# Scaling ahead of the sums in VectorE's step of a four-engine pipeline

## What was changed

In VectorE's program of a step, the block of "norm" moves from between the statistics of `y` and those of `z` to the head of the step, ahead of the sum, the skip and both statistics. No instruction is added or removed, and the other engines' programs stay as they are.

```diff
@@ -1594,6 +1594,21 @@
                 if q.s == ET // 2 + 3:
                     dve.wait_ge(newd_got, 16 * ET)
                     V.tensor_scalar(newd_edge[:], newd_i[:], float(-N), 0.0, ALU.add, ALU.max).then_inc(setup_dve, 1)
+                if q.norm is not None:
+                    k = q.norm
+                    dve.wait_ge(c_nm, k // 2 + 1)
+                    b, at0 = k // 2 % 2, R * (k % 2)
+                    if k >= EG:
+                        n = k - EG
+                        ge(dve, c_t3, n - 2)
+                        ge(dve, c_xst[n % 3], 16 * (n // 3))
+                        to = xC3[n % 3]
+                    else:
+                        to = X[:, k * R:k * R + R, :]
+                    for r in range(R):
+                        last = V.tensor_scalar(to[:, r, :], y2[k % 4][:, r, :], rn[:, b, 0, at0 + r:at0 + r + 1],
+                                               rn[:, b, 1, at0 + r:at0 + r + 1], ALU.mult, ALU.add)
+                    last.then_inc(c_xc, 1)
                 if q.sum is not None:
                     k = q.sum
                     rows = X[:, k * R:k * R + R, :] if k < EG else xin6[(k - EG) % 6]
@@ -1611,21 +1626,6 @@
                     dve.wait_ge(c_y, k + 1)
                     at0 = R * (k % 2)
                     rows_stats(st[:, k // 2 % 2, at0:at0 + R, :], lambda r: y2[k % 4][:, r, :], c_st1)
-                if q.norm is not None:
...
-                    last.then_inc(c_xc, 1)
                 if q.skip is not None:
                     k, n = q.skip, q.skip - EG
                     dve.wait_ge(c_z, n + 1)
```

## The computation

```python
x = layernorm(x + L0(x, ...))
x = layernorm(x + L1(edge_index, x))
# third layer
agg = segment_sum(x[src], dst)
h = (1 + eps) * x + agg
h = h @ W1.T + b1
h = (h - mean(h, axis=0)) * rsqrt(var(h, axis=0) + BN_EPS) * gamma + beta
h = relu(relu(h) @ W2.T + b2)
x = layernorm(x + (x + h))            # "sum", its statistics, "norm"
# fourth layer, for nodes without an edge
x = layernorm(x + x @ Wskip + bskip)  # "skip", its statistics, "out"
# nodes with an edge get attention over their edges on top (a later stage)
```

## Baseline

| | value |
|---|---|
| median of 3 runs | 2803.38 us |
| the profiled execution's own time | 2804.76 us |
| its span | 2802.5 us |
| TensorE matmul busy | 2262.2 us (81%) |
| VectorE busy | 2135.2 us (76%) |
| GpSimd busy | 2109.2 us (75%) |
| ScalarE busy | 1785.0 us (64%) |
| mean granted TensorE clock | 0.918 |
| first and last scaling instruction of the second pipeline (line 1626) | 1862.4 and 2407 us from the start |

### One profiled run, no edit

One profiled execution on the slowest core, in us unless ns is written; L12 is line 12 of the kernel. 1 busy time (PEld: TensorE's weight loads), 2 busy tenths in 40 slices (PEclk: granted clock), 3 DMA queues, 4 the chain that ended last, 5 costly groups with the idle time before them and its releaser, 6 DMA issues. The chain is left out here.

```text
span 2802.5 us, 46205 instructions
## 1 busy us (share of the span) xinstructions
PE 2262.2 (81%) x12335; PEld 1598.5 (57%) x12335; DVE 2135.2 (76%) x7999; ACT 1785.0 (64%) x3624; POOL 2109.2 (75%) x1659
## 2 busy tenths in 40 slices
PE   2999999999999999988971465666998889487874
PEld 1767667676666666766751454533666666344442
DVE  3777777777777777888863699957899999488886
ACT  2788887887777777544531477743788888433331
POOL 5899999989999998577782587758757773457775
PEclk9999999999999999999985688878999999787786
DMA  3434332222222211133337666625456664201110
GB/s 72 93 103 115 108 96 87 80 65 62 63 62 63 62 59 51 35 40 40 45 39 222 205 195 200 182 82 162 154 180 201 199 198 168 80 23 34 35 37 24
DMA packets 289688, 281.61 MB, mean 100 GB/s; under 512 B 52607, under 2 KB 201455, under 8 KB 289450
## 3 DMA queue, kind: packets, MB, share of 16 engines
q1 hardware_dynamic: 246249, 234.17, 27.2%
q0 software_dynamic: 43200, 44.70, 8.3%
HBM read 137.89 MB, written 142.34 MB: 100 GB/s over the span
## 5 line engine op out<-in xcount | busy, mean ns | idle before, releaser
L621 POOL TENSOR_TENSOR rn<-chv,mhalf 128x4 f32<-128x4 f32 (+2 forms) x368 | 738.7, 2017 | 289.5 <-DVE chv L1654 135.0
L874 PE MATMUL pm<-Wf,gT 128*128 128x128 f32 x3936 | 459.5, 275 | 0.0
L874 PEld LDWEIGHTS pm<-Wf,gT 128*128 128x128 f32 x3936 | 451.3, 192 | 12.9 <-issue 12.9
L842 PE MATMUL pm3a<-w_n,Wf 128*128 128x512 f32 x492 | 264.2, 619 | 21.7 <-ACT gT L1048 21.4
L1127 ACT ACTIVATE w_n<-pT,cols 128x512 f32<-128x512 f32 x123 | 95.6, 777 | 245.1 <-PE pT L807 245.1
L842 PE MATMUL pm3b<-w_n,Wf 128*128 128x512 f32 x492 | 251.2, 592 | 0.0
L807 PE MATMUL pT<-ident,w_xh 128*128 128x128 f32 x1032 | 167.2, 286 | 97.7 <-DVE w_xh L1390 46.5
L807 PEld LDWEIGHTS pT<-ident,w_xh 128*128 128x128 f32 x1032 | 119.2, 143 | 180.2 <-DVE w_xh L1390 73.3
L1048 ACT ACTIVATE gT<-pm3a,bf1c 128x512 f32<-128x512 f32 x246 | 167.3, 680 | 52.3 <-PE pm3a L842 52.3
L1052 ACT ACTIVATE oB<-ub,ynm 128x128 f32<-128x128 f32 x392 | 181.2, 489 | 0.0
L1384 DVE SCALAR_TENSOR_TENSOR rn<-chs,rn 128x4 f32<-128x4 f32 x127 | 22.3, 176 | 201.4 <-POOL rn L621 201.4
(11 more groups left out here) (340 smaller groups left out, 6330.5 us busy)
## 6 DMA issues: line engine op xcount, KB each, us to landing
table_y<-oB SPq DMA_DIRECT2D x97, 256.0 KB, 2.0
xin<-in_x_dram SPq DMA_DIRECT2D x66, 256.0 KB, 2.7
table_c<-oA SPq DMA_DIRECT2D x65, 256.0 KB, 2.0
out_dram<-s2b SPq DMA_DIRECT2D x65, 256.0 KB
table_y<-X SPq DMA_DIRECT2D x51, 256.0 KB, 4.0
gT<-table_y SPq DMA_DIRECT2D x38, 256.0 KB, 4.2
xin<-table_b SPq DMA_DIRECT2D x34, 256.0 KB, 3.3
table_b<-s2b SPq DMA_DIRECT2D x33, 256.0 KB
```

The costliest lines, as they stand in the source:

```text
L621: return POOL.tensor_tensor(out, in_, mhalf[:, 0:in_.shape[-1]], ALU.pow)
L842: pe.matmul(pm3[c % 2][:], Wf1[:, c * P:(c + 1) * P], f(w["n2"][:]), start=True, stop=True).then_inc(mm3_done, 1)
L874: mm = pe.matmul(pm4[:, r * D:(r + 1) * D], gT[:, c, r * P:(r + 1) * P], Wf2[:, c, :], start=(c == 0 and r == 0), stop=(c == 3), skip_grou ...
```

## Forecast, written ahead of the run

The prediction took a ring between TensorE and VectorE to bound the node step at 4.60 us, then VectorE, with 4.32 us expected. 0.28 us over 95 steps gave 27 us, hence 2776 us, likely between 2764 and 2794.

## On the chip

New time over old: 0.9848, so faster.

The changed kernel takes 2761.21 us (median of 4 runs, 2757.88 to 2765.59) against 2803.43 us before: a ratio of 0.9848, with a 95% interval of 0.9826 to 0.9870. That is 42 us faster. The forecast was 2776 us with a range from 2764, so the direction was right and the size was not: the gain is over one and a half times the 27 us expected.

The account below looks back on a forecast made before the run.

Parts of the forecast that it names:

- The ring: Node part: TensorE's pG transposes wait 0.48 us for VectorE's scaling, and transposes for VectorE's next sum follow; step 4.60 us.
- 95 full steps: Node part: of its 98 groups, 95 counted as full steps, each gaining 0.28 us, 27 us together.
- VectorE as the next limit: Node part: TensorE's 0.48 us wait and VectorE's 0.33 and 0.20 us waits go, leaving VectorE the limit at 4.22 us.
- The size of the step: Node part: the step falls from 4.60 to 4.32 us, a gain of 0.28 us.
- The margin: Node part: step taken as 4.32 us, not VectorE's 4.22, because TensorE (4.13) and ScalarE (4.05) stand close behind.
- The busy share: Node part: VectorE busy 91.72% of the 4.60 us step, taken as 4.22 us of work.
- The edge part: Edge groups: no gain counted, as VectorE is busy only 70.94 of 100 us and GpSimd 83.46.
- The risk to the other side: Node part: later sums and statistics delay GpSimd's power and ScalarE's output scaling; 0.2 us per step gives 2823; slower 0.05.

## Afterwards

### Why the prediction had the direction and mechanism right and the size wrong

The main cause of the 42 us gained is one ring between two engines that each run their programs in order. In the old order TensorE's last transposes of a step waited 0.48 us for VectorE's scaling, the transposes and the skip product that VectorE's next sums needed stood behind them, and the scaling stood behind those sums and a block of statistics. The ring took 4.62 us a step while VectorE's work, without waits, takes 4.16 us in the changed order. With the scaling first the ring no longer binds, VectorE is busy for 99.5 of 100 us, and the step is 4.156 us: 0.468 us less. Over the 95 full steps that the prediction counted this is 44.5 us; the spans of the two profiled executions differ by 44.8 us and the medians by 42.

- **The ring.** The prediction named it, and this was right. Two runs isolate it. With VectorE's order left as it was and TensorE's transposes of the scaled group made one step later instead, at the end of TensorE's step, the kernel took 2760.1 us, against 2761.2 us for the change. (That the two agree so closely is chance: there TensorE, at 4.13 us a step, was the limit.) With the scaling moved the other way, behind one more block of statistics, the step grew by 0.71 us to 5.33 us and the kernel took 2878.7 us; VectorE was then busy for only 79 of 100 us with the same work. The page "Perfetto Trace Analysis" of the Trainium skill, section "Identifying Dependency Chains", tells readers to look at the semaphores that an instruction waits on; here the waits alone (0.48 us on TensorE, 0.2 and 0.33 us on VectorE) named the ring's links, and the timeline gave its length.
- **VectorE as the next limit.** The prediction expected the waits of TensorE and VectorE to go and VectorE to be the limit. Right in kind: both engines' waits for each other vanished and VectorE's busy share rose from 91.7% to 99.5%. With 0.28 us of VectorE's work left out of the changed kernel, the step fell by 0.108 us.
- **The size of the step, the part that failed.** The prediction took 4.22 us as VectorE's work per step, added 0.10 us because TensorE and ScalarE stood close behind, and so had 4.32 us and a gain of 0.28 us a step. Measured were 4.156 and 0.468. Of the 0.19 us missed, 0.10 was that margin, 0.06 was VectorE's work taken too large, and 0.02 came from reading the old step off one instance (4.60) and not off ten pairs (4.624).
- **The margin was not due.** It had no row that showed such a loss. Engines at nearly equal load did not slow each other here: VectorE ran at 99.5% with TensorE at 98.8%, and with the scaling behind both sums, ahead of the statistics, both showed 100.0 of 100 us and the kernel took 2753.3 us. TensorE's own floor was also lower than its busy time said: the prediction had 4.13 us per step, while the step came down to 4.048 us when VectorE had less to do (2749.5 us with half of one block of statistics). The section "Identifying the Most-Contended Engine" of the page "Perfetto Trace Analysis" in the Trainium skill says that the busy share of the matmuls is not a good measure of how close a kernel is to the roofline, the limit that its work sets; the trace agrees, with 4.05 us for the same instructions.
- **The busy share overstated the work.** The prediction took VectorE's work as its busy share times the step. But VectorE's busy time per step fell from 4.24 us to 4.11 with the same instructions in the same order, when only TensorE's transposes came later (4.14 us in the changed kernel). Neighbours that do not wait overlap: a sum of 0.68 us is followed by the next 0.60 us after its start. In the old trace each wait had undone such an overlap, so 0.9172 x the old step counts time that a packed engine does not need. The section "Per-instruction lifecycle: what the profiler-reported window actually captures" of the same page of the Trainium skill says that a VectorE row lasts until its write is acknowledged, while the next instruction may begin to fetch before that; the 0.08 us of overlap fits this.
- **The edge part.** No gain was counted for the edge groups, and this was right: TensorE's first product of a node group starts 0.6 us earlier than before.
- **The risk to the other side.** The fear was that sums and statistics, pushed back by the scaling, would keep GpSimd's power and ScalarE's scaling of the output waiting. ScalarE's scaling does wait now, 0.4 us in every second step, but VectorE, the limit, stayed at 99.5% and the time fell. What the place at the head costs is something else: the scaling reads factors that the small operation just ahead of it makes, and starts 0.19 us behind it where a sum starts 0.07 us behind. That is about 6 us in all. Placed between the two sums instead, the scaling gave 2752.0 us.
- **The range** went down to 2764 us, which left too little room for VectorE's work without waits: the old step of 4.624 less 4.156 us, times the 95 steps, is 44 us and gives 2759, against the 2761.2 measured.

### What to carry to other kernels

In a pipeline of in-order engines, follow the ring from a wait of one engine through the other's program back to its start, and compare its length with the packed work of the busiest engine, the time its instructions take when none waits: here a reorder gained that difference, up to 51 us with the best place for the scaling. A cut can be made on either engine, but what is moved must not land inside another ring: the same transposes moved one step later gave 10 us between two matrix products and 43 us near the end of the step. Take the packed work from starts of neighbours that do not wait, and put something independent between an instruction that writes factors and the one that reads them.

### What the runs showed of the hardware

- VectorE: independent neighbours start before the row of the one ahead has ended: a 128x512 sum of 0.68 us is followed 0.60 us after its start, the small 128x16 operation of 0.16 us 0.07 us after its start. A reader of its result starts 0.19 us after it.
- VectorE: its busy time for the same instructions per step was 4.24 us with three waits in two steps, 4.20 us with about one wait a step, and 4.11 us with hardly any.
- TensorE's modelled busy time of the same step was 4.10 us in one kernel and 4.05 us in another, where it was the limit, at a granted clock of 1.00 in both.
